# A language-model tower on one core: the two ends of the program reordered, the first normalisation in four pieces, and another spread of the first task's maxima

### What is the reference?

```python
h = tok(x)                                     # gathered rows @ projections, times 16
# linear attention, 8 heads, chunks of 64, features exp(y), exp(-y)
h = h + attn(layernorm(h))                     # o * rsqrt(mean(o*o)) * rms_w @ Wo.T
# softmax attention; expert e = quarter of the 2048 tokens, uses m = 256 >> e columns
xn = layernorm(h) * w + b
q, k, v = (xn[..., :m] @ w_[:, :m].T + b_  for each quarter e)
out = softmax(q @ k.T / 16) @ v                # 8 heads of 32, keys: all 2048 tokens
h = h + residual_of(layernorm(h)) + out[..., :m] @ o_w[:m, :m].T + o_b[:m]
```

### What does the change do?

At the start: the weight products (`combine`) come before the first embeddings; four weight loads are issued behind the first gather; the first norm of block 1 and its transposes come before the rounding of Wo. In each turn ScalarE's first norm of block n+2 is cut into its four tiles, set between the high parts of queries and keys. The maxima begin at turn 5, and are seven a turn in most turns, eight in turn 15, none in turn 16. In the last task: scores go through five banks, the row sum of key tile 10 moves from GpSimd to TensorE, VectorE does the division, and the projections have a bank each.

```diff
-        FIRST = BLOCKS - 10
+        FIRST = BLOCKS - 11
...
-        for n in range(FIRST, BLOCKS - 1):
-            for c, count in enumerate(((2, 1, 2, 1), (2, 1, 1, 1), (2, 1, 1, 1))[(n - FIRST) % 3]):
-                r = (n - FIRST) // 3
-                at(n, f"tokens{c}", count, r - 1 if r and c == 0 and (n - FIRST) % 3 == 0 else None)
-        for c in range(4):
-            if c:
-                at(BLOCKS - 1, f"scores{c}", 2)
-            at(BLOCKS - 1, f"tokens{c}", (3, 2, 2, 3)[c], 2 if c == 0 else None)
-        at(BLOCKS, "normed", 2, 3)
-        at(BLOCKS, "projected", 6)
+        counts = {FIRST: (0, 2, 2, 1), FIRST + 2: (2, 2, 0, 2), FIRST + 7: (1, 1, 0, 2), BLOCKS - 1: (0, 3, 2, 3)}
+        turned_at = {FIRST + 3: 0, FIRST + 5: 1, FIRST + 8: 2, BLOCKS - 1: 3}
+        for n in range(FIRST, BLOCKS):
+            for c, count in enumerate(counts.get(n, (2, 2, 2, 1))):
+                at(n, f"tokens{c}", count, turned_at.get(n) if c == 0 else None)
...
+                sp.wait_ge(sem("gathered0"), 16 * TB)
                 for dst, name, what in ((wv_t, "Wv_t", "wv"), (fq_t, "q_w_t", "fq"), (fk_t, "k_w_t", "fk"),
                                         (fv_t, "v_w_t", "fv")):
                     sp.dma_start(dst[:, :, :], rows(a[name])).then_inc(sem(what + "_loaded"), 16)
...
-                    if n >= FIRST + 2 and (n - FIRST - 2) % 3 == 0 and n < BLOCKS:
-                        r = (n - FIRST - 2) // 3 + 1
+                    if n + 1 in (FIRST + 2, FIRST + 5, FIRST + 7):
+                        r = (FIRST + 2, FIRST + 5, FIRST + 7).index(n + 1) + 1
                         sp.wait_ge(*filled("max", 0, KT * r - 1))
                         first_keys(r, 3)
...
+                combine()
                 embeddings(0)
-                combine()
                 tokens_in(0)
...
                     if now:
                         outputs(n, 3)
+                    if far:
+                        first_norm(n + 2, [0])
                     if old:
                         queries_keys(n - 1, QK[(n - 1) % E][:1])
                     if now:
                         by_token(n, 3)
-                    if old:
-                        queries_keys(n - 1, QK[(n - 1) % E][1:])
                     if far:
-                        first_norm(n + 2)
+                        first_norm(n + 2, [1])
+                    if old:
+                        queries_keys(n - 1, QK[(n - 1) % E][1:2])
+                    if far:
+                        first_norm(n + 2, [2])
+                    if old:
+                        queries_keys(n - 1, QK[(n - 1) % E][2:3])
+                    if far:
+                        first_norm(n + 2, [3])
+                    if old:
+                        queries_keys(n - 1, QK[(n - 1) % E][3:])
+                    if far:
                         first_normed(n + 2)
...
                 for j in range(4):
                     feature(0, j)
+                first_norm(1)
+                attn_values(0)
+                first_normed(1)
                 act.wait_ge(sem("wo_scaled"), 1)
                 rounded(["wo"])
-                attn_values(0)
-                first_norm(1)
-                first_normed(1)
...
-                split(["proj", "proj_tail"])
+                split(["proj", "proj_tail", "wq0", "wk0", "wq1", "wk1"])
                 embeddings(0)
-                split(["wq0", "wk0", "wq1", "wk1"])
...
-        return [14, 15] if g < TASKS - 1 else [11, 12, 13, 14, 15]
+        return [14, 15] if g < TASKS - 1 else [10, 11, 12, 13, 14, 15]
...
-        return [0, 1, 4, 2, 7, 5, 10, 8] + ([13, 11] if g < TASKS - 1 else [])
+        return [0, 1, 4, 2, 7, 5] + ([10, 8, 13, 11] if g < TASKS - 1 else [8])
...
+        last_bank = score_bank + max_bank[1:3]
...
-                    if units_before[g] + u:
+                    if units_before[g] + u and not (g == TASKS - 1 and u):
                         pe.wait_ge(sem("projected_added"), units_before[g] + u)
...
+                        if g == TASKS - 1:
+                            if i >= len(last_bank):
+                                pe.wait_ge(sem("unit_emptied"), sem_base(g) + i - len(last_bank) + 1)
+                            elif i < 3:
+                                pe.wait_ge(sem("unit_emptied"), sem_base(g) - NU + last_in_bank(i) + 1)
+                            else:
+                                pe.wait_ge(sem("max_reduced"), units(TASKS - 1, NMAX - 1) + 1)
+                            return last_bank[i % len(last_bank)]
...
-                    project(TASKS - 1, u, max_bank[0])
+                    project(TASKS - 1, u, max_bank[u])
...
-                normalise(TASKS - 1)
...
+                dve.wait_ge(sem("inv_back"), TASKS)
+                dve.wait_ge(sem("projected"), units_before[TASKS - 1])
+                dve.tensor_tensor(o_out[:, :], o_raw[:, :], inv_rows[:, :], ALU.mult).then_inc(sem("out_ready"), 1)
```

More of the change, by code:

```diff
@@ L406, in _ @@
                     sp.dma_start(dst[:, :, :], rows(a[name])).then_inc(sem("combined_loaded"), 16)
+                for j in range(4):
+                    for dst, name in ((bq_feat, "fmq_b"), (bk_feat, "fmk_b"), (rms_col, "rms_w")):
+                        sp.dma_start(dst[DH * j:DH * j + DH, 0:1], column(a[name])).then_inc(sem("by_head_loaded"), 16)
+                sp.wait_ge(sem("gathered0"), 16 * TB)
                 for dst, name, what in ((wv_t, "Wv_t", "wv"), (fq_t, "q_w_t", "fq"), (fk_t, "k_w_t", "fk"),
@@ L409, in _ @@
                     sp.dma_start(dst[:, :, :], rows(a[name])).then_inc(sem(what + "_loaded"), 16)
-                for j in range(4):
-                    for dst, name in ((bq_feat, "fmq_b"), (bk_feat, "fmk_b"), (rms_col, "rms_w")):
-                        sp.dma_start(dst[DH * j:DH * j + DH, 0:1], column(a[name])).then_inc(sem("by_head_loaded"), 16)
                 sp.dma_start(wo_t[:, :, :], rows(a["Wo_t"])).then_inc(sem("wo_loaded"), 16)
@@ L429, in _ @@
                         first_keys(0, 3)
-                    if n >= FIRST + 2 and (n - FIRST - 2) % 3 == 0 and n < BLOCKS:
-                        r = (n - FIRST - 2) // 3 + 1
+                    if n + 1 in (FIRST + 2, FIRST + 5, FIRST + 7):
+                        r = (FIRST + 2, FIRST + 5, FIRST + 7).index(n + 1) + 1
                         sp.wait_ge(*filled("max", 0, KT * r - 1))
                         first_keys(r, 3)
-                        if r >= 2:
-                            first_rows(r - 2)
+                    if n - 1 in turned_at and turned_at[n - 1] < 3:
+                        first_rows(turned_at[n - 1])
                     if n == BLOCKS - 2:
@@ L445, in _ @@
                             first_values(j)
-                    if n == BLOCKS - 1:
-                        first_rows(2)
                     sp.wait_ge(sem("resid_ready"), n + 1)
@@ L780, in rounded, with normalize, first_norm @@
                         act.copy(dst[0], src).then_inc(sem("rounded"), 1)
-                def normalize(name, src, scale, shift):
-                    for tile in range(TB):
+                def normalize(name, src, scale, shift, tiles=range(TB)):
+                    for tile in tiles:
                         ins = act.activation(normed[:, tile, :], src[:, tile, :], ACT.Identity,
                                              scale=scale[:, tile:tile + 1], bias=shift[:, tile:tile + 1])
-                    ins.then_inc(sem(name + "_ready"), 1)
-                def first_norm(f):
+                    if tiles[-1] == TB - 1:
+                        ins.then_inc(sem(name + "_ready"), 1)
+                def first_norm(f, tiles=range(TB)):
                     act.wait_ge(sem("x1_stats"), f + 1)
-                    normalize("x1", h_sb[:, f % 4], scale_1, shift_1)
+                    normalize("x1", h_sb[:, f % 4], scale_1, shift_1, tiles)
                 def second_norm(n):
@@ L936, in _ @@
                 rounded(["proj", "proj_tail"])
-                embeddings(0)
                 for k in range(KD):
@@ L940, in _ @@
                     rounded([f"wq{k}", f"wk{k}"])
+                embeddings(0)
                 tokens_in(0)
@@ L1661, in turn @@
                         act.wait_ge(sem("unit_done"), count)
-                        act.activation(probs[:, kt % RING, j * 512:j * 512 + 512], score_bank[i % 3][:, :],
+                        src = last_bank[i % len(last_bank)] if g == TASKS - 1 else score_bank[i % 3]
+                        act.activation(probs[:, kt % RING, j * 512:j * 512 + 512], src[:, :],
                                        ACT.Exp, scale=SCALE).then_inc(sem("unit_emptied"), 1)
```

### What did one profiled run look like?

The page is one execution under the profiler, slowest core; times in us unless marked ns, Lnnn a source line. Parts: engine busy times, 40 slices in busy tenths (PEclk is TensorE's granted clock), DMA queues, the critical chain, the costliest instruction groups (busy, mean ns, idle before and its releaser), DMA issues.

```text
span 1614.0 us, 33358 instructions
## 1 busy us (share of the span) xinstructions
PE 1522.9 (94%) x13184; PEld 1024.3 (63%) x13184; DVE 1194.3 (74%) x2796; ACT 902.7 (56%) x1778; POOL 811.7 (50%) x368
## 2 busy tenths in 40 slices
PE   4899999999999999987799999999999999999997
PEld 4788888888888888765455555545555555455532
DVE  3567777788787887778688877887888888868820
ACT  3545555555555554432466666666666666656664
POOL 4011111211021100102498789878988797877885
PEclk9999999999999999997799999999999999989999
DMA  6003335332322322253566585476665855766433
GB/s 132 19 19 97 85 84 123 97 84 80 86 60 73 84 77 64 79 148 108 135 144 147 138 196 122 95 187 157 133 144 118 200 127 128 170 140 148 108 77 72
DMA packets 96955, 180.99 MB, mean 112 GB/s; under 512 B 25132, under 2 KB 58976, under 8 KB 85600
## 3 DMA queue, kind: packets, MB, share of 16 engines
q1 hardware_dynamic: 84848, 105.81, 24.3%
q0 software_dynamic: 11568, 73.01, 22.1%
q10 hardware_dynamic: 384, 0.03, 0.0%
HBM read 68.73 MB, written 47.97 MB: 72 GB/s over the span
## 4 chain that ended last, share of the span: by engine, by line
PE 50%; ACT 1%; DVE 0%; issue 0%; POOLq 0%; ACTq 0%; DVEq 0%
PE ab L1598 17%; PE ab L1543 15%; PE ab L1511 13%; PE ab L1571 2%; PE ab L1555 2%; PE ab L1525 1%; ACT probs L1662 1%; PE ab L1518 0%; DVE res L1763 0%; POOLq L1393 0%; DVE wide L1742 0%; DVE inv_rows L1748 0%; ACT wide L1640 0%; ACTq L1661 0%; DVE inv L1744 0%
## 5 line engine op out<-in xcount | busy, mean ns | idle before, releaser
L1662 ACT ACTIVATE probs<-ab 128x512 f32<-128x512 f32 x960 | 498.8, 602 | 292.1 <-PE ab L1598 290.2
L1726 DVE TENSOR_REDUCE part_max<-ab 128x1 f32<-128x512 f32 x888 | 550.7, 681 | 122.3 <-PE ab L1511 121.2
L1705 POOL TENSOR_TENSOR prob_sum<-prob_sum,probs 128x2048 f32<-128x2048 f32 x118 | 548.9, 4652 | 51.2 <-ACT probs L1662 29.4
L1598 PE MATMUL ab<-qs,ks 98*128 98x512 f32 x960 | 406.4, 429 | 9.8 <-ACT probs L1662 5.0
L1511 PE MATMUL ab<-ks,qs 96*128 96x512 f32 x888 | 361.0, 407 | 0.0
L1598 PEld LDWEIGHTS ab<-qs,ks 98*128 98x128 f32 x960 | 182.4, 191 | 231.2 <-ACT probs L1662 120.6
L1543 PE MATMUL ab<-probs,vs 128*32 128x512 f32 x1920 | 257.4, 608 | 0.0
L333 POOL TENSOR_SCALAR resid<-h,res_scale,shift 128x256 f32<-128x256 f32 x64 | 35.0, 560 | 399.0 <-DVE shift L1000 376.1
L1511 PEld LDWEIGHTS ab<-ks,qs 96*128 96x128 f32 x888 | 170.7, 192 | 36.6 <-DVE part_max L1726 8.9
L138 POOL DMA_INDIRECT emb<-in_emb,index x64 | 62.6, 978 | 245.4 <-PE tb L502 229.7
L1033 DVE TENSOR_TENSOR attn_t<-four,mask 128x512 f32<-128x512 f32 x128 | 82.3, 684 | 26.7 <-PE four L574 25.1
(11 more groups left out here) (179 smaller groups left out, 2637.7 us busy)
## 6 DMA issues: line engine op xcount, KB each, us to landing
probs<-probs POOLq DMA_DIRECT2D x59, 1024.0 KB, 6.9
ks<-scr_hi SPq DMA_DIRECT2D x76, 256.0 KB, 5.8
scr_hi<-hi SPq DMA_DIRECT2D x52, 256.0 KB, 3.1
scr_lo<-lo SPq DMA_DIRECT2D x52, 256.0 KB, 3.1
ks<-scr_lo SPq DMA_DIRECT2D x38, 256.0 KB, 6.1
vs<-scr_v SPq DMA_DIRECT2D x35, 256.0 KB, 7.2
scr_v<-v SPq DMA_DIRECT2D x16, 512.0 KB, 4.1
qs<-scr_hi SPq DMA_DIRECT2D x120, 64.0 KB, 6.3
```

The costliest lines, as they stand in the source:

```text
L1598: pe.matmul(out[:, :], ks[slot[load_of[g][j]]][0:NEG, kt * P:kt * P + P], qs[g % 3][0:NEG, j * 512:j * 512 + 512], start=True, stop=True)\
L1662: act.activation(probs[:, kt % RING, j * 512:j * 512 + 512], score_bank[i % 3][:, :], ACT.Exp, scale=SCALE).then_inc(sem("unit_emptied"), 1)
L1705: pool.tensor_tensor(acc, other, probs[:, kt % RING, :], ALU.add)\
L1726: dve.tensor_reduce(part_max[:, r % 2, qt, j:j + 1], max_bank[units(g, i) % 3][:, :], AX.X, ALU.max)\
```

### How fast was the old version?

| | before |
|---|---|
| time, median of 3 (lowest, highest) | 1616.89 us (1610.1, 1617.73) |
| profiled execution: its time, its span | 1615.7 us, 1614.0 us |
| mean granted TensorE clock | 0.968 of full |
| PE, DVE, ACT, POOL busy | 94%, 74%, 56%, 50% |
| PE busy of 40 us: 0 to 40, 720 to 760, 760 to 800 | 17.5, 28.2, 27.5 us |
| PE busy from 300 to 400 us | 97.5 us |

### Faster or slower?

New time over old: 0.9886, so faster.

| | before | changed |
|---|---|---|
| time, median (lowest, highest) | 1615.20 us (1610.1, 1617.73) | 1596.55 us (1593.94, 1597.79) |
| profiled execution: its time, its span | 1615.7, 1614.0 us | 1593.94, 1592.2 us |
| mean granted TensorE clock | 0.968 | 0.971 |
| PE, DVE, ACT, POOL busy | 94, 74, 56, 50% | 95, 75, 57, 50% |

The ratio of the times is 0.9886 (0.9857 to 0.9916). Timed again it is 0.9871 (0.9845 to 0.9897).

A forecast was written before the change was run, and what follows sets the result against it. TensorE, busy 94% of the span, was taken to set the pace nearly everywhere. The terms summed to -21 us; as part of such gains usually meets a new wait, the forecast was 1597 us, range 1587 to 1609.

The forecast's parts named there:

- Start: Before turn 0: four weight loads behind the first gather, 2 to 3 us; second block's normalisation, 2 us more; together -4.5 us.
- Start, the second part: Second block's normalisation, which stood behind a copy and the values though its shift was ready, gives 2 us more.
- Turns: End of each turn: normalisation made between high parts removes most of TensorE's 13.7 us of waits, some returning; -8 us.
- Maxima: Sixteen maxima moved from turns 15 and 16 into full turns, 0.235 us each: +3.8 us; turn 16's gave 0.
- Keys in turn 15: Turn 15 loses half its maxima and a 4.2 us key wait, but second task's keys are needed earlier: -4 us.
- Last task: Five banks let scores and exponentials both run; TensorE's work (about 40 us against 48) bounds it, GpSimd just behind: -6.5 us.
- Tail: Kernel's end: division leaves GpSimd (1.29 us), the two projections no longer wait for each other (second 2.06 us): -2 us.
- The way to the other side: Fuller turns 5 to 14 cost VectorE 10 us, keys stall turn 15 5 us, GpSimd holds last task: 1622 us.

### Why was the prediction right?

It was 1597 us with a range of 1587 to 1609; 1596.55 us was measured. As a change it was -20 us, from 1616.89 us; between the medians it is -18.7 us, as the kernel before was at 1615.20 us in the timing beside the changed one. The total moved as forecast and most of the mechanisms were there, but part of the closeness is luck: in the traces the start and turn 15 gave 4.5 us more than their terms, the full turns and the last task 3.9 us less. One whole part, the new spread of the maxima, gave nothing.

The main cause of the gain is waiting taken away at the two ends: 7.9 us before the first turn and 7.1 us behind the start of the last task, of 21.8 us between the traces. With the weight loads alone put back the first turn began 6.0 us later, and with three banks alone put back the last task took 5.9 us longer. The middle gave 6.8 us. All of this is read from one trace of each kernel: the total times with one part put back had ratios to the kernel before of 0.9865 to 0.9921, with intervals that overlap the changed kernel's, 0.9857 to 0.9916.

- Start, forecast -4.5 us, measured -7.9. This is the term that was most off. It counted 2 to 3 us for the four 256 KB weight loads that shared the DMA engines with the gathered rows. With those loads alone put back the first transposes begin at 16.55 us, not 11.94, and turn 0 6.0 us later. The changed start itself varies between executions, with turn 0 at 47.6 to 49.4 us in six traces. At equal half clock in the start (10.2 us) the loads' place is worth 4.7 us and the order of the engines' work 1.8 us, so about 1.4 of the 7.9 us are the execution's. The Trainium skill, in DMA: Bandwidth & Descriptors, Queues, rings and completion order, says that each DMA engine goes round its queue rows packet by packet; that the gather (one queue) is held up by loads of another agrees with these 4.6 us. The same edit delayed the small weight products by 2.3 us.
- Start, the second part. The normalisation of block 1 moved ahead of a copy and the values, forecast 2 us. From the end of the features' exponentials to the transposes of that block it was 4.2 us before and is 2.0 us now: as forecast. Not foreseen: the weight products, now first, have TensorE at work, and the twelve transposes that follow take 1.50 us, not the 2.79 us that they took behind an engine idle from the start. The Trainium skill, TensorE: Matmul & The Clock Gate, What's actually happening, has the idle array at half clock until work releases it; these durations agree, though the profile's clock shows nothing below full in that stretch (1.00 from 16.1 to 18.9 us). It is no sure gain: in two other traces with the products first the same transposes took 2.37 and 2.79 us.
- Turns. Cutting the normalisation in pieces between the high parts was to give 8 us. TensorE's wait for the block fell from 13.7 to 3.6 us, its whole idle time in turns 1 to 13 from 12.8 to 6.3 us, and with the piece put back whole it was 12.8 us again: 6.5 us of idle time, so the step held, with a forecast of 8 us about a fifth too large. The turns with four high parts, in place of three, had the same idle time either way, 1.8 us together. In total time it is not settled: with the normalisation whole the kernel's ratio to the one before was 0.9892, within the interval of the changed kernel's 0.9886.
- Maxima. Sixteen moved into full turns, forecast +3.8 us at 0.235 us each. With the old spread alone put back those turns were 5.5 us shorter, 0.34 us for each: 0.27 us of TensorE's work, and 1.2 us of idle time in all, for which the prediction had no term. With the 6.5 us of the item above that leaves -1.0 us for turns 0 to 14, where the traces have -1.8, the kernel before with 27 us at half clock there and the changed one with 24. Turns 15 and 16 gave 5.1 us, forecast 4. Turn 15 had all of it: from turn 16's first transposes to the attention stage's first exponential it is 31.8 us before and 31.9 us now, so its eight maxima had indeed sat in idle time. Together the new spread gave nothing: the attention stage began at 773.84 us with it and at 773.36 us without it.
- Keys in turn 15. That the wait of 4.2 us would go and another, for the second task's keys, come in its place was right; that one is 1.8 us.
- Last task, forecast -6.5 us, measured -5.0. The mechanism was right: three banks make scores and exponentials take turns (2.6 us a tile), five let TensorE run on (2.13 us). With three banks put back the task took 48.15 us against 42.24. The forecast started from 48 us where the trace has 47.27, and had GpSimd's additions "just behind". They are just ahead: ScalarE waited 4.6 us for one, which cost TensorE 2.2 us. With one addition less, its row sum on TensorE and a merging transfer issued earlier, the task took 40.76 us, all of it TensorE's work. Without that row sum of 0.86 us this is 39.9 us, as the estimate of about 40 us had it. In three more traces of the same last task it took 43.8 to 46.2 us, with waits for GpSimd of 4.6 to 6.3 us and 3.4 to 6.8 us of half clock, so the gain of 5.0 us is not the same in every execution.
- Tail, forecast -2 us, measured -2.1. The division takes 0.70 us on VectorE against 1.29 on GpSimd. The two projections, one behind the other on TensorE, take 3.24 us and only one addition follows, against 1.15, 0.70, 2.06 and 0.69 us: 0.8 us from each of the two. The last 0.6 us, not foreseen, lie before the division: less of TensorE's work was left behind the last exponential. These parts were not put back alone, so the item rests on the two traces.

The way to the other side came in small. Fuller turns were to make TensorE wait for VectorE: the sixteen maxima brought 1.2 us of idle time, as above. Earlier keys were to stall turn 15 by 5 us: it was 1.8 us. GpSimd's additions were to hold the last task: they did, for 2.2 us of TensorE's time.

### What carries over to other kernels?

Where one engine is full nearly everywhere, look at the ends: there the place of four loads and two more banks for the one last task gave 10 to 12 of 22 us. Work moved from an idle stretch into a full one is paid in full, with the idle time that it brings (0.34 us for a score tile here, forecast 0.235). When a wait of one engine goes, count what the bottleneck engine lost, not what the waiter waited: 4.6 us of ScalarE's wait cost TensorE 2.2 us.

### What did the runs show of the hardware?

The granted clock of TensorE falls to its lower level (half) also while the engine is full. Here is the window of 20 us around such a stretch in the changed kernel: PE is busy in all 20.00 us, the clock is 0.66 of full (13.7 us at half).

```profile
1405.00:1425.00 20.00, 20.00 (x84) 11.58 (x77) 10.39 (x21) 7.50 (x15) 17.86 (x6) 0.66 0.38 79
```

The kernel before has such a stretch at 1422.5 us. In both, task 12 takes 61.6 us. Four of the altered kernels, with the same code there, had 3.4 us of half clock or none in it and took 55.5 to 57.0 us; one of them had its 13.7 us in task 4 instead, 61.6 us where the others took 55.5. One such stretch is worth about 6 us, more than most parts of this change. Two executions of the kernel before fit that: 1608.12 us at a mean clock of 0.974 and 1617.38 us at 0.967. The mean clock does not explain all: three executions of the changed kernel at 0.971 took 1593.02, 1593.94 and 1597.79 us. So a part worth 0.3% is read from the trace's stretches, with the half clock in each counted, not from a median of four.
